# First norm split over VectorE and ScalarE, two K groups of the next head moved ahead, first weights issued at once

### Which function is being tuned?

```python
# x: (8, 2048, 2048) f32, 16 heads of 128, causal
x = x + _layernorm(_L0_attn_ref(_layernorm(x, axis=-1), W_Q, W_K, W_V, W_O, b_Q, b_K, b_V, b_O), axis=-1)
x = x + _layernorm(_L0_ffn_ref(_layernorm(x, axis=-1), weight, bias), axis=-1)
# _L0_ffn_ref: the weight is binarized, sign(w) * mean(|w|) of its row
```

### Which lines change?

- The right half of each normed tile is written by ScalarE, as x * rstd + nmr; nmr = -mean * rstd comes from GpSimd. The first x tile is loaded in two halves.
- All weights of head 0 are issued by GpSimd at the start, in pieces, without waiting for x; those of head 1 are issued when tiles 14 and 15 of x have landed (before: after tiles 7 and 10).
- K groups 0 and 1 of head 1 ("FK") are computed at the end of the first stage, behind the column sums, and taken out of head 0's fill, which is spread over all 39 steps.
- The order of the groups in the first stage, the ring of their banks and the order of VectorE's last operations change; the squares of Q get a buffer of their own (sqa); the small constants are loaded in another order, and ScalarE loads its function table ahead with an Ln on a constant.

```diff
-    kn = [("K", i) for i in range(4)] + [("Q", 0), ("Q", 1), ("NK", 0), ("Q", 2), ("Q", 3)]
+    kn = [("K", i) for i in range(2 if h == 0 else 0, 4)]
+    kn += [("Q", 0), ("Q", 1), ("NK", 0), ("Q", 2), ("Q", 3)]
...
-        spans = [(groups, 0.0, total / max(5.1, total / 39.0))]
+        spans = [(groups, 0.0, 39.0 if h == 0 else total / max(5.1, total / 39.0))]
...
+    sqa = WS[:, 24704:26752]
...
-    ringA = [fb[0], fb[1], sc[0], sc[1]]
+    ringA = [sc[0], sc[1], fb[0], fb[1]]
...
-    order_a = [("T", 0)]
-    for t in range(14):
+    order_a = [("T", 0), ("T", 1), ("V", 0), ("T", 2), ("V", 1), ("T", 3), ("V", 2), ("V", 3), ("K", 0),
+               ("T", 4), ("V", 4), ("Q", 0), ("T", 5)]
+    for t in range(5, 14):
         order_a += [("T", t + 1), ("V", t)]
         if t % 4 == 3:
             order_a.append(("K", t // 4))
-        if t % 4 == 0 and t > 0:
+        if t % 4 == 0:
             order_a.append(("Q", t // 4 - 1))
-    order_a += [("T", 15), ("K", 3), ("Q", 3), ("V", 14), ("V", 15)]
-    order_a += [("NK", 0), ("NQ", 0)]
+    order_a += [("T", 15), ("V", 14), ("K", 3), ("Q", 3), ("V", 15), ("NK", 0), ("NQ", 0), ("FK", 0), ("FK", 1)]
...
     # VectorE
+        def apply_a(t):
+            e.drain()
+            e.wait_ge(a_rstd, t + 1)
+            if t >= 4:
+                e.wait_ge(a_tr, 2 * (t - 4) + 1)
+            e.tensor_scalar(ln1bf[t % 4][:, 0:1024], xa[t % 4][:, 0:1024], mv2[t % 3][:, 0:1], rstd[t % 3][:, 0:1],
+                            ALU.subtract, ALU.mult).then_inc(a_app, 1)
...
-                for half in range(2):
-                    e.tensor_scalar(ln1bf[u % 4][:, half * 1024:(half + 1) * 1024],
-                                    xa[u % 4][:, half * 1024:(half + 1) * 1024],
-                                    mv2[u % 3][:, 0:1], rstd[u % 3][:, 0:1],
-                                    ALU.subtract, ALU.mult).then_inc(a_app, 1)
+            if t < NT:
+                stats_a(t)
+            if t > 1:
+                apply_a(t - 1)
...
         v_evac(0, 13, bank_a[("V", 13)])
+        v_evac(0, 14, bank_a[("V", 14)])
         square(0, 0)
-        v_evac(0, 14, bank_a[("V", 14)])
+        square(0, 1)
+        norm_max(0, 0, bank_a[("NK", 0)])
+        norm_max(0, 1, bank_a[("NQ", 0)])
         v_evac(0, 15, bank_a[("V", 15)])
-        norm_max(0, 0, bank_a[("NK", 0)])
-        square(0, 1)
-        norm_max(0, 1, bank_a[("NQ", 0)])
...
     # ScalarE
+        def apply_right(t):
+            e.wait_ge(a_nmr, t + 1)
+            if t >= 4:
+                e.wait_ge(a_tr, 2 * (t - 4) + 2)
+            e.activation(ln1bf[t % 4][:, 1024:2048], xa[t % 4][:, 1024:2048], AF.Identity, bias=nmr[t % 3][:, 0:1],
+                         scale=rstd[t % 3][:, 0:1]).then_inc(a_apc, 1)
...
                 t = u + 2
                 if t < NT:
...
+                    rstd_a(t)
                 for half in range(2):
                     e.wait_ge(a_tr, 2 * u + half + 1)
                     e.copy(lnT[:, half * 8:half * 8 + 8, u * 128:(u + 1) * 128],
                            ta[2 * (u % 2) + half][:, 0:1024].rearrange("p (c q) -> p c q", c=8)).then_inc(a_ev, 1)
+                    if half == 0 and t < NT:
+                        apply_right(t)
...
+        kq_evac(1, "K", 0, bank_a[("FK", 0)])
         bound(0)
         exponential(0)
         exponential(1)
+        kq_evac(1, "K", 1, bank_a[("FK", 1)])
...
     # GpSimd
-        e.wait_ge(s_const, 16 * 5)
-        e.wait_ge(s_x[0], 16)
-        e.dma_start(wv0, wv_h.ap()[0]).then_inc(s_w0[2], 16)
-        e.wait_ge(s_x[1], 16)
-        e.dma_start(wk0, wk_h.ap()[0]).then_inc(s_w0[0], 16)
-        e.dma_start(wq0, wq_h.ap()[0]).then_inc(s_w0[1], 16)
-        e.wait_ge(s_x[3], 32)
-        e.dma_start(wk1, wk_h.ap()[1]).then_inc(s_wk, 16)
-        e.dma_start(wq1, wq_h.ap()[1]).then_inc(s_wq, 16)
-        e.wait_ge(s_x[2], 48)
-        e.dma_start(wv1, wv_h.ap()[1]).then_inc(s_wv, 16)
+        def shift(t):
+            e.wait_ge(a_rstd, t + 1)
+            if t >= 3:
+                e.wait_ge(a_apc, t - 2)
+            e.tensor_scalar(nmr[t % 3][:], mv2[t % 3][:, 0:1], rstd[t % 3][:, 0:1], -1.0,
+                            ALU.mult, ALU.mult).then_inc(a_nmr, 1)
+
+        for c in range(0, 16, 4):
+            e.dma_start(wv0[:, c * 256:(c + 4) * 256], wv_h.ap()[0][:, c * 256:(c + 4) * 256]).then_inc(s_w0[2], 16)
+        for c in (0, 8):
+            e.dma_start(wk0[:, c * 128:(c + 8) * 128], wk_h.ap()[0][:, c * 128:(c + 8) * 128]).then_inc(s_w0[0], 16)
+        for c in (0, 8):
+            e.dma_start(wq0[:, c * 128:(c + 8) * 128], wq_h.ap()[0][:, c * 128:(c + 8) * 128]).then_inc(s_w0[1], 16)
+        for t in range(NT):
+            if t >= 14:
+                e.wait_ge(s_x[t % 4], 16 * (t // 4 + 1))
+            if t == 14:
+                e.dma_start(wk1, wk_h.ap()[1]).then_inc(s_wk, 16)
+            if t == 15:
+                e.dma_start(wq1, wq_h.ap()[1]).then_inc(s_wq, 16)
+                e.dma_start(wv1, wv_h.ap()[1]).then_inc(s_wv, 16)
+            shift(t)
...
     # SyncE
         for t in range(4, NT):
-            e.wait_ge(a_app, 2 * (t - 4) + 2)
+            e.wait_ge(a_app, t - 3)
+            e.wait_ge(a_apc, t - 3)
             e.dma_start(xa[t % 4], x_h.ap()[t * 128:(t + 1) * 128, :]).then_inc(s_x[t % 4], 16)
```

More of the change, by code:

```diff
@@ L155, in build_program @@
     rstd = [nc.alloc_sbuf_tensor(f"rstd_{i}", [128, 1], F32) for i in range(3)]
+    nmr = [nc.alloc_sbuf_tensor(f"nmr_{i}", [128, 1], F32) for i in range(3)]
+    warm = nc.alloc_sbuf_tensor("warm", [128, 2], F32)
     corr = nc.alloc_sbuf_tensor("corr", [128, 6], F32)
@@ L169, in build_program @@
     zv = [zb[i][:, 0:2 * VW].rearrange("p (b e) -> p b e", b=2) for i in range(3)]
-    ringA = [fb[0], fb[1], sc[0], sc[1]]
+    ringA = [sc[0], sc[1], fb[0], fb[1]]
     sem = nc.alloc_semaphore
     s_const, s_eye, s_x = sem("const"), sem("eye"), [sem(f"x{i}") for i in range(4)]
+    s_x0, s_small, s_warm = sem("x0_left"), sem("small"), sem("warm")
+    a_apc, a_nmr = sem("a_apc"), sem("a_nmr")
     s_w0 = [sem(f"w0{n}") for n in "kqv"]
@@ L200, in freed @@
                 "V": (v_ev, 16 * (h // 2 + 1) + i + 1), "AL": (al_ev, i + 1),
-                "VA": (v_ev, 16 * (NPAIR - 1) + i + 1), "VB": (v_ev, 16 * NPAIR + i + 1), "P": (p_ev, i + 1)}[kind]
+                "VA": (v_ev, 16 * (NPAIR - 1) + i + 1), "VB": (v_ev, 16 * NPAIR + i + 1), "P": (p_ev, i + 1),
+                "FK": (k_ev, 4 + i + 1)}[kind]
     def msk_done(n):
@@ L212, in build_program @@
             order_a.append(("K", t // 4))
-        if t % 4 == 0 and t > 0:
+        if t % 4 == 0:
             order_a.append(("Q", t // 4 - 1))
-    order_a += [("T", 15), ("K", 3), ("Q", 3), ("V", 14), ("V", 15)]
-    order_a += [("NK", 0), ("NQ", 0)]
+    order_a += [("T", 15), ("V", 14), ("K", 3), ("Q", 3), ("V", 15), ("NK", 0), ("NQ", 0), ("FK", 0), ("FK", 1)]
     stage_a = [key for key in order_a if key[0] != "T"]
     bank_a = {key: ringA[m % 4] for m, key in enumerate(stage_a)}
+    before_a = {key: stage_a[m - 4] for m, key in enumerate(stage_a) if m >= 4}
     bank_of, before = {}, {}
-    last_two = []
+    last_two = [(-1, "FK", 0), (-1, "FK", 1)]
     for h in range(H):
@@ L246, in transposes_a @@
             for half in range(2):
-                e.wait_ge(a_app, 2 * t + half + 1)
+                e.wait_ge((a_app, a_apc)[half], t + 1)
                 if t > 1:
@@ L254, in transposes_a, with group @@
                 ins.then_inc(a_tr, 1)
-        def group(kind, i, bank, wk, wq, wv, par):
-            if kind == "K" or kind == "Q":
-                w = wk if kind == "K" else wq
+        def group(kind, i, bank, wk, wq, wv, sq):
+            if kind == "K" or kind == "Q" or kind == "FK":
+                w = wq if kind == "Q" else wk
                 for c in range(NCH):
@@ L263, in group @@
                     if c == NCH - 1:
-                        ins.then_inc(k_mm if kind == "K" else q_mm, 1)
+                        ins.then_inc(q_mm if kind == "Q" else k_mm, 1)
                     yield
@@ L292, in group @@
                 for j in range(4):
-                    ins = e.matmul(bank[32 * j:32 * j + 32, :], onem[:, 0:32], sqb[:, j * 512:(j + 1) * 512],
+                    ins = e.matmul(bank[32 * j:32 * j + 32, :], onem[:, 0:32], sq[:, j * 512:(j + 1) * 512],
                                    start=True, stop=True)
@@ L305, in filler @@
                         e.wait_ge(s_wk, 16 * (h + 1))
-                        if h == 0:
-                            e.wait_ge(nq_rd, 1)
                     if kind == "Q" and i == 0:
@@ L320, in filler @@
                         e.wait_ge(f_abs, 4 * NCH)
-                    yield from group(kind, i, bank_of[(h, kind, i)], wk1, wq1, wv1, 0)
+                    yield from group(kind, i, bank_of[(h, kind, i)], wk1, wq1, wv1, sqb)
         def score(n):
@@ L365, in tensor @@
             if m >= 4:
```

(92 more changed lines are left out.)

### What does the profiler show before the change?

How to read it: one execution, slowest core, us unless ns; L and a number is a source line. 1 busy time by engine, 2 the same in 40 slices (tenths; PEclk the granted TensorE clock), 3 DMA queues, 4 the chain that set the end, 5 groups by cost and what they waited for, 6 DMA issues and landing times.

```text
span 1474.0 us, 28139 instructions; the slowest of 8 cores (1463.5 to 1474.0 us)
## 1 busy us (share of the span) xinstructions
PE 1400.4 (95%) x9608; PEld 811.6 (55%) x9608; DVE 708.8 (48%) x1410; ACT 617.6 (42%) x1025; POOL 228.7 (16%) x350
## 2 busy tenths in 40 slices
PE   3698999999999999999999999999999999999994
PEld 2564656656566566565665665666444444444441
DVE  4772225444454354442121221223876776776775
ACT  1453555554555555555555555654221221221221
POOL 0000011011111110210111222123011111111112
PEclk9899999999999999999999999999999999999997
DMA  9850124232422522421321465328434335545312
GB/s 213 236 187 9 23 63 81 85 95 51 118 62 55 144 62 58 101 48 22 58 38 26 75 125 102 75 59 253 73 96 145 102 96 138 110 96 145 88 54 85
DMA packets 123656, 138.31 MB, mean 94 GB/s; under 512 B 103680, under 2 KB 104832, under 8 KB 114304
## 3 DMA queue, kind: packets, MB, share of 16 engines
q1 hardware_dynamic: 113888, 97.71, 23.4%
q0 software_dynamic: 9632, 38.80, 14.7%
HBM read 124.96 MB, written 29.36 MB: 105 GB/s over the span
## 4 chain that ended last, share of the span: by engine, by line
PE 87%; DVE 5%; DMA 4%; issue 1%; DVEq 1%; ACT 1%; POOLq 0%; SPq 0%; ACTq 0%
PE fb L261 29%; PE fb L268 12%; PE sc L420 9%; PE zb L353 8%; PE sc L333 8%; PE zb L408 7%; PE fb L408 7%; DMA r<-x 4%; PE zb L420 3%; PE fb L276 2%; DVE st L434 1%; DVE ws L631 1%; PE fb L283 1%; PE sc L408 1%; DMA zs<-ws 1%
## 5 line engine op out<-in xcount | busy, mean ns | idle before, releaser
L695 ACT ACTIVATE ws<-sc,mneg 128x512 bf16<-128x512 f32 (+3 forms) x640 | 395.1, 623 | 402.0 <-PE sc L333 399.2
L261 PE MATMUL fb<-r,ws 128*128 128x512 bf16 x1920 | 481.1, 380 | 2.5 <-ACT ws L673 1.2
L261 PEld LDWEIGHTS fb<-r,ws 128*128 128x128 bf16 x1920 | 185.6, 98 | 174.8 <-issue 8.8
L782 POOL TENSOR_TENSOR ws<-ws,tri_sb 128x128 bf16<-128x128 bf16 x256 | 114.9, 452 | 799.2 <-ACT ws L695 798.1
L353 PE MATMUL zb<-ws 128*128 128x129 bf16 x2176 | 228.4, 221 | 0.0
L333 PE MATMUL sc<-ws 128*128 128x512 bf16 (+3 forms) x640 | 221.8, 348 | 1.7 <-DVE red L469 1.0
L353 PEld LDWEIGHTS zb<-ws 128*128 128x128 bf16 x2176 | 170.2, 98 | 94.7 <-issue 6.4
L268 PE MATMUL fb<-ws,r 128*128 128x256 bf16 x1536 | 196.7, 273 | 2.9 <-DVE ws L444 2.9
L487 DVE RECIPROCAL rz<-zb 128x2 f32<-128x2 f32 x128 | 21.7, 170 | 329.0 <-PE zb L353 328.8
L662 ACT ACTIVATE rstd<-mv,small_sb 128x1 f32<-128x1 f32 x64 | 18.8, 294 | 370.9 <-DVE mv L436 139.5
L268 PEld LDWEIGHTS fb<-ws,r 128*128 128x128 bf16 x1536 | 149.0, 98 | 37.1 <-issue 5.8
(11 more groups left out here) (93 smaller groups left out, 1249.2 us busy)
## 6 DMA issues: line engine op xcount, KB each, us to landing
r<-x SPq DMA_DIRECT2D x24, 1024.0 KB, 8.9
r<-fwt SPq DMA_DIRECT2D x16, 1024.0 KB, 5.1
out<-ws SPq DMA_DIRECT2D x16, 1024.0 KB, 5.1
zs<-ws SPq DMA_DIRECT2D x64, 128.0 KB, 2.2
r<-wo POOLq DMA_DIRECT2D x16, 512.0 KB, 11.1
ws<-x SPq DMA_DIRECT2D x8, 1024.0 KB, 7.9
ws<-wk POOLq DMA_DIRECT2D x15, 512.0 KB, 5.2
ws<-wq POOLq DMA_DIRECT2D x15, 512.0 KB, 5.6
```

Source lines behind the costliest of these rows:

```text
L261: ins = e.matmul(bank[:], w[:, c * 128:(c + 1) * 128], lnT[:, c, i * 512:(i + 1) * 512], start=(c == 0), stop=(c == NCH - 1))
L695: e.activation(P[n % NPT][:, c0:512], sc[n % 3][:, c0:512], AF.Exp, bias=mneg[h % 2][:, 0:1], scale=C_ATTN).then_inc(t_exp, 1)
L782: e.tensor_tensor(blk, blk, tri[:], ALU.mult).then_inc(t_msk, 1)
```

### How long did it take before?

| | us |
|---|---|
| median of 3 runs | 1475.94 (1475.79 to 1476.12) |
| profiled execution | 1475.58 |
| its span, slowest core (5) | 1474.0 |
| spans of the eight cores | 1463.5 to 1474.0 |
| TensorE busy | 1400.4 (95%) |
| VectorE busy | 708.8 (48%) |
| ScalarE busy | 617.6 (42%) |
| GpSimd busy | 228.7 (16%) |

### What did the forecast say?

The prediction took the x tiles to decide when TensorE can work in the first stage, with VectorE nearly full from 39 to 92 us. Gains of 10 + 2 + 3.5, about 15 us, gave 1461 us, range 1451 to 1470.

### What happened to the run time?

Change in run time: +0.25%.

The changed kernel takes 1.0025 times the time of the kernel before, 95% interval 1.0016 to 1.0034: median 1480.1 us against 1475.9 us, 3.7 us more by the ratio, where 1461 us were forecast. Some executions of either kernel are far longer than the rest, whatever the kernel; the ratios here leave them out, so a ratio says more than a median.

The account below looks back on a forecast made before the run.

Parts of the forecast that it names:

- K 3 behind V 14: End of the first stage: placing K 3 behind V 14 covers some 2 us of the wait for the last copies.
- the two K groups of head 1: End of first stage: run while head 0's bound is computed, filling most of TensorE's 3.8 us idle; 3.5 us in the sum.
- ScalarE has room: First stage: ScalarE can take about a microsecond a tile of norm on top of its 2.0 us of copies.
- Its own worst case: First stage: ScalarE waits in order, frees x buffers late, tile pace lengthens a microsecond; 1488 us, slower 0.06.
- Half of the norm off VectorE: First stage, VectorE nearly full from 39 to 92 us: 12.3 us leave it over sixteen tiles, about 10 by tile 13.
- The weights moved, zero net: Weight loads: head 0's delay x0, x1 to x3 come a little earlier, head 1's leave the x tiles; zero net.
- The wait that ends at 39.1 us: Start of the first stage: x1 makes everything wait until 39.1 us.

### Why was the prediction wrong?

**The main cause is the order of the first groups, which the prediction did not price: its sum (10 us for the norm, 2 for K 3 behind V 14, 3.5 for the two K groups of head 1) has no term for it.** The change puts the transposes of tile 4 behind K 0 and those of tile 5 behind V 4 and Q 0. ScalarE runs its instructions in program order, and its order follows that list: it stood idle 5.60 us ahead of K 0's evacuation and 8.51 us ahead of Q 0's, while tile 7's reciprocal deviation, ready at 54.85 us, waited behind them until 69.83. VectorE, and with it the x buffers and the DMA engines, waited for it. With only those two tiles put back in their old place the changed kernel took 0.9945 of the time of the kernel before, instead of 1.0025: 11.8 us, and the sign. The first bound, which ends the stage, came at 123.9 us before (mean of the eight cores), at 131.0 after the change and at 120.6 with the two tiles put back. The Trainium skill, "PSUM — Partial Sum Buffer", section "Engine vs sequencer instructions", calls ScalarE's queue strictly FIFO; the trace agrees, with 15.0 us that a ready instruction waited.

**"ScalarE has room": the step that failed.** The prediction gave ScalarE half of the norm because it had idle time; it counted ScalarE's busy time. What mattered was where in its order an instruction stands, and behind which wait: with the new order ScalarE stood idle for 5.60 and 8.51 us while work for it was ready. Its own worst case named this mechanism (ScalarE waits in order and frees the x buffers late) but as a microsecond on every tile, 1488 us at 6 in 100; it was one stall of 9 us beyond the usual pace, between tiles 8 and 9, and some 2 to 2.5 us more before and behind it.

**Half of the norm off VectorE, 10 us: mis-sized.** The prediction took VectorE as nearly full from 39 to 92 us and each microsecond off it as one off the stage. VectorE's tile did become 0.7 us shorter, 4.10 instead of 4.82 us. But TensorE needs about 4.4 us a tile (transposes 0.9, V 1.75, and 27.6 us of K and Q over sixteen tiles). Below that VectorE sets nothing. And VectorE was not full: in the kernel before it waited 4.8 us for x in that time (3.09 ahead of tile 9 and 1.67 ahead of tile 12). With the order mended and the norm back on VectorE alone the kernel took 0.9955, against 0.9945 with the split: 1.5 us, not told apart from zero. Tile 15 came 4.7 us earlier, the first bound 1.1 us.

**The weights moved, zero net: two parts, neither zero.** The prediction had head 0's weights delay x0 and bring x1 to x3 forward. It was the other way: in the kernel before, the statistics of x0 to x3 began at 7.36, 14.03, 19.35 and 27.77 us, after the change at 7.43, 18.61, 31.15 and 34.85. The wait that ends at 39.1 us, which the prediction took for x1, is x4's, whose load is issued when tile 0 is normed; it ends at the same time (39.27 and 39.58), which kept the loss small. With the waits of head 0's weights put back the changed kernel took 1.0008 instead of 1.0025, and with the order mended 0.9928 instead of 0.9945: 2.5 us each time, at the edge of what the intervals tell, and the first bound came 2.4 and 2.7 us earlier. Head 1's weights, no longer among the x tiles, seem to have gained: with the order mended and the norm on VectorE alone, the 4.8 us of waits for x were down to 0.2 and tile 15's statistics began at 93.65 us instead of 97.58. This was not tried alone. The Trainium skill, "DMA: Bandwidth & Descriptors", section "Issuing engines are not separate DMA queues", says that transfers from all issuers interleave on the same 16 engines; the trace agrees, with DMA shares of 0.99 to 1.05 from 10 to 30 us in both kernels and x2 delayed by 11.8 us.

**The K groups of head 1 behind the norms, 3.5 us: right.** TensorE is busy 9.82 us of the 10 between 120 and 130 us, 6.24 before. Without them the kernel with order and weights mended took 0.9949 instead of 0.9928: 3.1 us, the intervals overlapping; the heads from the first bound to the last took 852.2 us without them and 848.5 with them, as a mean over the cores.

**K 3 behind V 14, 2 us: the wait is gone** (1.72 us ahead of K 3 before, none after); it was not tried alone, and neither were the ring of the banks or the new order of VectorE's last operations.

With order and weights mended the kernel takes 1466.3 us, 0.72% or 10.6 us below the kernel before. By the ratio the change took 1479.6 us, 18.6 more than the forecast 1461; the order explains 11.8 of them and the weights of head 0 2.5. The other 4.3 are less than the 8.5 us that the split fell short of its 10, so something else gained; the waits for x that are gone are of that size, but it was not taken apart. In that kernel the first bound came 6.0 us earlier than before (123.9 to 117.9, mean of the cores) where 12 were forecast for the stage, and the last head took up to 4 us more.

As a mean over the eight cores the change brings the first bound 7.1 us later, wins 3.9 us between the first bound and the last (852.8 to 848.9) and loses 1.8 us in the last head (41.8 to 43.6). From the slowest core before to the slowest after the first two cancel (last bound at 981.8 us and at 981.4), and the last head is 4 us longer. That loss in the last head is not the order's: with the two tiles put back it is there too (45.7 us on the slowest core). Why it comes is open, see below.

### What carries over to other kernels?

An engine with idle time is not free to take work: look up what stands ahead of the new instruction in that engine's program order, and what that waits for. In a pipeline whose engines follow one common list of groups, a producer's next step (here the transposes and copies of the next tile) belongs ahead of a long consumer group, so that the evacuation which waits for the group blocks nothing that is ready. And price a reordering like any other part of a change: here it weighed 11.8 us, more than the 10.6 us that all the rest gained with order and weights mended.

### What did the runs show beyond that?

- From the last bound of the softmax to the last exponential all eight cores took 41.4 to 42.1 us in the one profile of the kernel before; after the change they took 41.1 to 45.5, four of them over 45. On the slowest core 2.4 us of it sit in a wait for the store of z (11.20 us, 8.83 before), in a stretch in which the DMA engines were busy to 0.83 (0.66 before). In the kernel before the cores reached that bound within 10.4 us of each other, after the change within 3.4; but closeness does not explain it, for the changed kernel with the weights' waits put back had a spread of 11.3 us and up to 46.0 us there, and the kernel before with the new order alone 10.9 and up to 45.9. Whether the change causes it at all is open.
- The stall cost TensorE more than idle time. It stood idle from 57.1 to 60.9 us; the granted clock fell to 0.50 (1.2 GHz) in this pause, stayed there from 60.9 to 66.5 us, while TensorE worked without a break, and was back at 1.00 (2.4 GHz) from 67. After the next pause (70.9 to 73.9 us) it was 0.50 again until 77. V 4, Q 0 and V 5 took 3.57, 4.90 and 3.46 us; with the two tiles put back, at a granted clock of 1.00, they took 1.91, 3.62 and 1.91. That is 4.5 us in three groups; how much of the 11.8 us it makes was not taken apart.
- GpSimd's small operation for the norm (nmr, 128x1) took 0.26 to 0.36 us in eleven of its sixteen runs. In the other five it began within 0.1 us of a half norm on VectorE (as at 70.61 and 70.56 us), took 0.8 us and ended with it, and ScalarE's half began 0.3 us later. So on a tile that is late, ScalarE's half comes behind VectorE's and not beside it.
- The same half tile, 128x1024 from f32 to bf16, took 0.82 us on VectorE and 1.24 us on ScalarE.
